# Reordered engine streams and a regrouped ending in a grouped-query attention and int8-FFN kernel

**Trace summary.** The page is one execution under the profiler, slowest core; times in us unless marked ns, Lnnn a source line. Parts: engine busy times, 40 slices in busy tenths (PEclk is TensorE's granted clock), DMA queues, the critical chain, the costliest instruction groups (busy, mean ns, idle before and its releaser), DMA issues.

```text
span 851.4 us, 23731 instructions
## 1 busy us (share of the span) xinstructions
PE 771.7 (91%) x8390; PEld 652.4 (77%) x8390; DVE 635.0 (75%) x1392; ACT 628.7 (74%) x1733; POOL 573.3 (67%) x527
## 2 busy tenths in 40 slices
PE   4899899898999999999999999999999998999882
PEld 3678788686888777878878877888888877888771
DVE  6757577575788778777778777777778767777885
ACT  4688588585778777877778777887778767787772
POOL 4467656785766878677786878677786868576403
PEclk9999999999999999999999999999999999999995
DMA  7246444464444445455544454455554345354300
GB/s 256 54 111 147 96 92 119 98 151 101 98 96 111 115 115 117 101 119 119 115 101 107 110 120 111 103 116 119 118 121 97 98 115 115 77 113 96 81 1 25
DMA packets 56996, 91.02 MB, mean 107 GB/s; under 512 B 12592, under 2 KB 19248, under 8 KB 56880
## 3 DMA queue, kind: packets, MB, share of 16 engines
q1 hardware_dynamic: 53808, 79.02, 40.2%
q0 software_dynamic: 3072, 10.49, 5.0%
HBM read 16.06 MB, written 2.10 MB: 21 GB/s over the span
## 4 chain that ended last, share of the span: by engine, by line
PE 53%; POOL 13%; issue 9%; DMA 8%; DVE 7%; SPq 5%; ACT 5%; ACTq 0%; POOLq 0%; DVEq 0%
PE x_bank L619 15%; PE t_bank L730 9%; PE o_bank L746 8%; PE s_bank L715 8%; PE s_bank L716 6%; DMA qT<-wv 5%; POOL wv L488 4%; PE s_bank L717 3%; SPq L338 3%; ACT prob L1015 2%; DMA swp<-raw 2%; PE t_bank L619 2%; PE ot_bank L794 2%; SPq L312 1%; POOL raw L450 1%
## 5 line engine op out<-in xcount | busy, mean ns | idle before, releaser
L1015 ACT ACTIVATE prob<-s_bank,neg_max 128x384 f32<-128x384 f32 (+3 forms) x512 | 266.5, 530 | 89.0 <-DVE neg_max L1347 88.8
L1347 DVE TENSOR_REDUCE neg_max<-s_bank 128x1 f32<-128x384 f32 (+3 forms) x352 | 216.9, 635 | 94.5 <-PE s_bank L717 92.0
L1336 DVE SCALAR_TENSOR_TENSOR probT<-t_bank,probT 128x512 f16<-128x512 f32 x320 | 215.8, 683 | 27.6 <-ACT probT L1027 24.4
L1027 ACT ACTIVATE probT<-t_bank 128x512 f16<-128x512 f32 x320 | 189.7, 600 | 59.3 <-PE t_bank L730 53.8
L715 PE MATMUL s_bank<-kT,qT 128*128 128x384 f32 (+3 forms) x512 | 195.7, 384 | 25.3 <-DMA qT<-wv 23.0
L730 PE MATMUL t_bank<-ident,prob 128*128 128x128 f32 x1280 | 199.2, 278 | 11.3 <-ACT prob L1015 9.2
L716 PE MATMUL s_bank<-kT,qT 128*128 128x384 f32 (+3 forms) x512 | 166.8, 326 | 0.0
L488 POOL TENSOR_TENSOR wv<-raw,wv 128x512 fp32r<-128x512 f32 x62 | 79.4, 1281 | 123.7 <-ACT wv L983 123.7
L730 PEld LDWEIGHTS t_bank<-ident,prob 128*128 128x128 f32 x1280 | 136.4, 141 | 20.7 <-ACT prob L1015 13.6
L746 PE MATMUL o_bank<-value,probT 128*128 128x64 f16 x3840 | 141.0, 194 | 0.0
L746 PEld LDWEIGHTS o_bank<-value,probT 128*128 128x128 f16 x3840 | 132.5, 99 | 2.3
(11 more groups left out here) (121 smaller groups left out, 975.2 us busy)
## 6 DMA issues: line engine op xcount, KB each, us to landing
qT<-wv SPq DMA_DIRECT2D x248, 128.0 KB, 2.3
swp<-raw SPq DMA_DIRECT2D x320, 64.0 KB, 2.4
kT<-key_pair SPq DMA_DIRECT2D x128, 128.0 KB, 2.4
wg_raw<-in_w_group POOLq DMA_DIRECT2D x16, 384.0 KB, 4.8
wg_raw<-in_w_group POOLq DMA_DIRECT2D x16, 256.0 KB, 4.5
resid<-in_x SPq DMA_DIRECT2D x4, 512.0 KB, 7.9
out<-resid SPq DMA_DIRECT2D x16, 128.0 KB, 2.0
wo_stage<-in_w_out SPq DMA_DIRECT2D x4, 256.0 KB, 3.0
```

The costliest lines, as they stand in the source:

```text
L1015: nc.scalar.activation(prob[:, slot:slot + blocks, h, :], s_bank[G % SCORE_BANKS][:, at * n:(at + 1) * n].rearrange("p (k n) -> p k n", n= ...
L1027: nc.scalar.activation(turned_half[B % TURNED][HI], t_bank[B % TURN_BANKS][:, :], ACT.Copy, scale=PROB_SCALE).then_inc(probT_hi, 1)
L1336: nc.vector.scalar_tensor_tensor(out=turned_half[B % TURNED][LO], in0=t_bank[B % TURN_BANKS][:, :], scalar=PROB_SCALE, in1=turned_half[B % ...
L1347: nc.vector.tensor_reduce(neg_max[:, s % 2, u:u + len(heads)], s_bank[G % SCORE_BANKS][:, 0:len(heads) * n].rearrange("p (h n) -> p h n", ...
```

**Starting point.**

| | us |
|---|---|
| median of 3 runs | 855.2 |
| lowest, highest | 850.78, 858.17 |
| the profiled execution's own time | 853.25 |
| its span in the profile | 851.4 |
| TensorE matmul busy | 771.7 (91%) |
| VectorE busy | 635.0 (75%) |
| ScalarE busy | 628.7 (74%) |
| GpSimd busy | 573.3 (67%) |

**Computes.**

```python
x = x + attn(layernorm(x), Wq, Wk, Wv, Wo)     # x: (4, 512, 256), 32 query heads, 8 key heads, head size 64
x = x + ffn(layernorm(x), weight, w_scale, bias)

def attn(x, Wq, Wk, Wv, Wo):
    q, k, v = heads(x @ Wq), heads(x @ Wk), heads(x @ Wv)
    q, k = apply_rope(q, pos), apply_rope(k, pos)
    k, v = repeat(k, 4), repeat(v, 4)
    scores = where(causal, q @ k.T / sqrt(64), min)
    return (softmax(scores) @ v) @ Wo

def ffn(x, weight, w_scale, bias):
    scale = maximum(max(abs(x), axis=-1), 1e-7) / 127.0
    q = clip(round(x / scale), -128, 127)            # per token
    return ((q @ weight.T) * scale * w_scale + bias).astype(float16)
```

**Patch.** Queries: the two DMAs of the high parts are issued as soon as the high part is there, those of the low parts after it. GpSimd does the second low part ahead of the key sum, the LayerNorm and the scale work. ScalarE does one exponential ahead of `keep_high(s + 1, 0)` and the second Wo part earlier in the step. TensorE and VectorE do the quantised tile's transposition and its clip ahead of score group 7 and its maximum. At the end, ScalarE normalises tile 13, VectorE takes the maxima of the four tiles first and scales in two pairs, and does the second rounding step of tiles 13 to 15, which ScalarE did.

```diff
 def place_queries(s, j):
-                sp.wait_ge(lo_kept, tile_no(s, j) + 1)
                 if s == 1:
                     sp.wait_ge(q_placed[1 - j], 64)
                     sp.wait_ge(q_placed[j], 64)
                 q_hi, q_lo = query_parts(s, j)
+                sp.wait_ge(hi_kept, tile_no(s, j) + 1)
                 for a in range(2):
-                    h = 2 * j + a
-                    rows = slice(64 * a, 64 * a + 64)
-                    sp.dma_start(qT[s % 2][0:64, h, :].bitcast(f32), q_hi[rows, :].bitcast(f32)).then_inc(q_placed[j], 16)
-                    sp.dma_start(qT[s % 2][64:128, h, :].bitcast(f32), q_lo[rows, :].bitcast(f32)).then_inc(q_placed[j], 16)
+                    sp.dma_start(qT[s % 2][0:64, 2 * j + a, :].bitcast(f32),
+                                 q_hi[64 * a:64 * a + 64, :].bitcast(f32)).then_inc(q_placed[j], 16)
+                sp.wait_ge(lo_kept, tile_no(s, j) + 1)
+                for a in range(2):
+                    sp.dma_start(qT[s % 2][64:128, 2 * j + a, :].bitcast(f32),
+                                 q_lo[64 * a:64 * a + 64, :].bitcast(f32)).then_inc(q_placed[j], 16)
...
 # GpSimd, in each step
                 rotate_keys_second(s + 2)
-                rotate_keys_sum(s + 2)
...
-                for f in normalised_tiles(s):
-                    normalise_done(f)
                 for f in biased_tiles(s):
                     add_bias(f)
                     add_residual(f)
+                keep_low(s + 1, 1)
+                rotate_keys_sum(s + 2)
+                for f in normalised_tiles(s):
+                    normalise_done(f)
                 scale_inputs(scaled_tiles(s))
-                keep_low(s + 1, 1)
...
 # GpSimd, after the loop
-            for f in range(LOOP_TILES, LAST_TILE):
-                normalise_done(f)
+            normalise_done(LOOP_TILES)
+            normalise_done(LOOP_TILES + 2)
...
 # TensorE, turn_quant
-                pe.wait_ge(q_ready, f + 1)
+                if f <= LOOP_TILES:
+                    pe.wait_ge(q_ready, f + 1)
+                else:
+                    pe.wait_ge(dve_whole, f - LOOP_TILES)
...
 # TensorE, in each step
                 out_product(s - 1, 3)
+                turn_quant(done_tile(s))
                 scores(s, 7)
-                turn_quant(done_tile(s))
...
 # ScalarE
+            def normalise_done(f):
+
+                act.wait_ge(mean_off_done, 4)
+                act.wait_ge(out_ready, f % LOOP_TILES + 1)
+                nc.scalar.activation(done_xn(f), resid[:, token_tile(f), :], ACT.Identity,
+                                     bias=mean_off[:, f:f + 1], scale=rstd[:, f:f + 1]).then_inc(act_xn_done, 1)
...
                 exponentials(s, 1, 2)
+                exponentials(s, 1, 3)
                 keep_high(s + 1, 0)
-                exponentials(s, 1, 3)
...
                 exponentials(s, 2, 1)
+                if s % 2 == 1:
+                    keep_wo(s + 2)
                 exponentials(s, 2, 2)
...
                 keep_high_keys(s + 2)
-                if s % 2 == 1:
-                    keep_wo(s + 2)
...
                 if s == STEPS:
+                    normalise_done(ACT_TILE)
                     root(4, slice(LAST_TILE, TOK_TILES))
...
-            for f in range(LOOP_TILES, TOK_TILES):
+            round_tile(LOOP_TILES)
+            to_whole(LOOP_TILES)
+            for f in range(LOOP_TILES + 1, TOK_TILES):
                 round_tile(f)
-                to_whole(f)
...
 # VectorE
+            def scale_inputs(tiles):
+
+                dve.wait_ge(amax_done, tiles[-1] + 1)
+                cols = slice(tiles[0], tiles[-1] + 1)
+                nc.vector.tensor_scalar(in_scale[:, cols], in_scale[:, cols], QUANT_EPS, 1.0 / QUANT_MAX,
+                                        ALU.max, ALU.mult).then_inc(in_scale_done, len(tiles))
+                invert_scales(tiles)
+
+            def to_whole(f):
+
+                dve.wait_ge(q_rounded, f + 1)
+                nc.vector.tensor_scalar(qi(f), q_magic(f), ROUND_MAGIC, None, ALU.subtract).then_inc(dve_whole, 1)
...
                     finish_root(3, slice(LOOP_TILES, LAST_TILE))
+                    offset_means(3, slice(ACT_TILE, ACT_TILE + 1))
...
+                keep_quant(done_tile(s))
                 maxima(s, 7)
-                keep_quant(done_tile(s))
...
             absolute_maximum(LOOP_TILES)
+            absolute_maximum(LOOP_TILES + 1)
+            scale_inputs((LOOP_TILES, LOOP_TILES + 1))
             finish_root(4, slice(last, last + 1))
-            scale_input(LOOP_TILES)
...
-            for f in range(LOOP_TILES + 1, TOK_TILES):
-                absolute_maximum(f)
-                scale_input(f)
-                keep_quant(f - 1)
-                scale_product(f - 1)
+            absolute_maximum(LOOP_TILES + 2)
+            absolute_maximum(last)
+            scale_inputs((LOOP_TILES + 2, last))
+            keep_quant(LOOP_TILES)
+            to_whole(LOOP_TILES + 1)
+            to_whole(LOOP_TILES + 2)
+            scale_product(LOOP_TILES)
+            keep_quant(LOOP_TILES + 1)
+            to_whole(last)
+            keep_quant(LOOP_TILES + 2)
+            scale_product(LOOP_TILES + 1)
             keep_quant(last)
+            scale_product(LOOP_TILES + 2)
             scale_product(last)
```

More of the change, by code:

```diff
@@ L43 @@
 LAST_TILE = TOK_TILES - 1
+ACT_TILE = LOOP_TILES + 1
 ROOT_BITS = float(0x5F3759DF)
@@ L194, in attention_ffn_kernel @@
         ffn_done, product_scaled, biased, out_ready = sem("ffn_done"), sem("product_scaled"), sem("biased"), sem("out_ready")
+        act_xn_done, dve_whole = sem("act_xn_done"), sem("dve_whole")
         last_biased, last_ready, stored = sem("last_biased"), sem("last_ready"), sem("stored")
@@ L1408, in absolute_maximum @@
                     dve.wait_ge(last_xn_done, 1)
+                elif f == ACT_TILE:
+                    dve.wait_ge(act_xn_done, 1)
                 else:
-                    dve.wait_ge(xn_done, f + 1)
+                    dve.wait_ge(xn_done, f + 1 if f < ACT_TILE else f)
                 nc.vector.tensor_reduce(in_scale[:, f:f + 1], done_xn(f), AX.X, ALU.max,
```

**Estimate beforehand.** The prediction took TensorE to bound the steps, chiefly by waiting for the placed queries. Its terms, 16 + 2 + 4 = 22 us off 855.2, made 833 us; it said 834 us, range 825 to 845.

**Outcome.** The kernel now needs 5.0% less time.

The changed kernel takes 811.44 us (median of 4 runs, 810.61 to 815.46) against 856.14 us for the kernel before on the same chip (4 runs): the ratio is 0.9497, with a 95% interval of 0.9442 to 0.9551. The profiled execution's span went from 851.4 to 809.3 us.

What follows compares the result with a forecast made beforehand.

Steps and rivals of the forecast that it cites:

- wait for the placed queries: First score product of a step on TensorE: 23.0 us in 16 waits, nearly all exposed to the change, 16 us counted.
- the issues: Two high-part DMAs issued while GpSimd still subtracts: 0.50 + 0.60 = 1.1 us out from behind the low part.
- up to 3 x 4.0 = 12 us: Three early steps, GpSimd waiting for the second Wo part: the earlier copy removes the longest query waits, up to 12 us.
- The discount for waits that come back: Steps: of 23 us exposed, 16 us counted, since part would return as waits for closely handing-over VectorE and ScalarE.
- The other 13 query waits: Score products outside the three early steps: about 11 us shared, 0.85 us each, less than the 1.1 us gained on each.
- The quantised tile: Clip ahead of a maximum: returns 2 us of the FFN product's 8.5 us wait, since score group 7 starts later.
- way to the other side: Exponential before first high part delays GpSimd's chain about 0.7 us a step; 32 steps could lose 0.3 us each, ending at 861.
- The ending: Last tiles, 3.29 us apart: three intervals overlap with maxima first and roundings spread, about 1.3 us less each, 4 us.

**Why the prediction was wrong.**

**What bounded the kernel: right.** The forecast named TensorE as the bound and its wait for the placed queries (the first score product of a step needs their high and low parts landed in qT), 23.0 us before, as the largest gap in the steps. In the changed kernel this wait is 1.9 us. That is the main cause of the measured 43 us: 21.1 us of waits gone, and with them the 7.9 us that TensorE lost at 1.2 GHz behind the longest of them. With ScalarE's second Wo copy moved up alone the kernel took 837.0 us, about 16 us less; with the early DMAs of the high parts alone it took 840.9 us, 12 us less, and the three longest waits went from 4.00, 3.94 and 3.99 us to 2.67, 2.63 and 2.70 us, so the issues gave 1.3 us each where the forecast had 1.1 us. With GpSimd's order undone in the changed kernel it took 815.1 instead of 811.4 us.

**The step that failed first: a wait was counted at its own length.** The forecast took "up to 3 x 4.0 = 12 us" for the three early steps in which GpSimd waited for the second Wo part. Their sum was right, but behind each wait TensorE's granted clock stood at 0.50 for several microseconds: at 103 to 109 us it was busy for 5.29 of 6.00 us at a clock of 0.50. Over the loop this was 7.9 us lost before and 0.0 us after, a term that the sum didn't have. The kernel with only the Wo copy moved shows it: 10.9 us less of waiting, yet about 16 us less time, with the loss to the clock down from 7.9 to 3.4 us. The profile before could have told: its step 2 to 3 took 25.39 us without any query wait, against 22.87 us after the change, and the clock's column of that stretch reads 0.50.

**The discount for waits that come back: wrong.** Of 23 us exposed, the forecast counted 16, because VectorE and ScalarE "hand over closely" and part would return as waits for them. None returned: of TensorE's other waits in the loop none grew, and all 21.1 us were kept. The other 13 query waits were taken at their mean, 0.85 us, below what the early issues give; four of them were longer (1.33, 1.42, 1.44 and 1.92 us), and with the early DMAs alone eight of them still held 2.8 us in all.

**The quantised tile: the term was mis-sized.** Counted was 2 us of 8.5, with a later score group 7 as the reason. Alone, this part took the wait from 8.5 to 2.1 us and the kernel from 853.4 to 846.9 us, 6 us. The later score group cost nothing that shows.

**The exponential moved ahead: told as the risk, in fact both.** The forecast's way to the other side was that it delays GpSimd's chain. Alone on the kernel before, it does: 856.65 us, a ratio of 1.0039 (1.0011 to 1.0067), with query waits grown from 23.0 to 25.4 us and the loss to the lower clock from 7.9 to 14.4 us. But the forecast passed over what this order gives: 18 transpositions had waited 9.2 us for that exponential, and 8.0 us of it went. In the changed kernel, where the queries come early, putting the exponential back behind the high part cost 5 us by the medians (816.9 and 811.4), of which the steps themselves show 16 x 0.22 = 3.5 us, an estimate from two of them (23.18 and 23.19 us instead of 22.96 and 22.97). The same edit has the opposite sign on the two kernels; that the query chain had no slack in one and some in the other is the reading of it, from query waits of 25.4 us in one and 1.9 us in the other.

**The ending: right in kind, the term a little large.** Counted were 4 us, for three distances of 3.29 us between tiles, but only two were that long; the first was 1.25 us. From the start of step 31 to the end, the kernel after takes 42.62 us instead of 45.50, 2.9 us less. No run did this part alone, but all five kernels with the old ending take 45.1 to 46.1 us there, and all three with the new one 42.1 to 42.6 us. The roundings of the last two tiles lie directly behind each other, where tiles had followed at 3.29 us. In the changed kernel GpSimd ends last, at 806.39 us with tile 14, half a microsecond behind VectorE; how much larger the gain could be without that was not tried.

The sum, corrected: 21.1 (query waits) + 7.9 (clock) + 6.4 (FFN product) + 2.9 (ending) + 3.5 (16 waits for the exponential at the 0.22 us that one was worth in the changed kernel) = 41.8 us, beside 42 us between the spans. The last term is an estimate from two steps. What stays rough is how the query waits' gain divides between the parts, as they overlap: each alone gave 16, 12 and 6 us, while undoing the exponential's or GpSimd's order in the full kernel cost 4 to 8 us each, with intervals that touch that of the changed kernel and 1.6 to 1.7 us of the spans' difference ahead of the first steps.

**What to carry to other kernels.**

When the bounding engine waits a few microseconds for a chain that others run, read the granted clock behind the wait as well: here three waits of 4 us and one of 1.9 us cost another 7.9 us. Start each part of a transfer on the semaphore of that part, so that issuing overlaps the arithmetic for the rest: this alone took the wait from 23.0 to 10.8 us. A reordering that feeds one chain at the cost of another can't be judged alone: one edit here cost 0.4% by itself, and gave some 3.5 to 5 us, 0.4 to 0.7%, in the full change.

**What the runs showed of the hardware that was not expected.**

Waits of 1.4 to 1.5 us before a step's first product had either sign for the clock. In the kernel before and in the one with only the quantised tile's part moved, step 18 begins behind a wait of the same length:

```profile
494.53 0.30 PE L715 MATMUL s_bank<-kT,qT 128*128 128x128 f32 x1 [1.42 <-DMA qT<-wv]
```

```profile
492.15 0.30 PE L715 MATMUL s_bank<-kT,qT 128*128 128x128 f32 x1 [1.42 <-DMA qT<-wv]
```

Behind the first the granted clock stays at 1.00, behind the second it is 0.57:

```profile
494.00:500.00 6.00, 5.47 (x59) 4.41 (x59) 3.81 (x8) 3.35 (x14) 4.46 (x4) 1.00 0.79 196
```

```profile
493.00:497.00 4.00, 4.00 (x37) 2.96 (x37) 2.00 (x5) 1.93 (x9) 3.07 (x3) 0.57 0.89 224
```

In the same way the 1.44 us at step 10 of the kernel before left the clock at 1.00, while with the Wo copy moved alone the 1.38 us at that step were followed by a stretch at 0.58 (290 to 294 us), and with the exponential put back in the changed kernel 1.48 us at step 23 were followed by 1.7 us lost. All waits of 1.9 us and more in the loops had the slow stretch behind them: that of 1.92 us, the three of 2.40 to 2.43 us with the exponential moved alone, the three of 2.63 to 2.70 us with the high parts' DMAs alone, and those of about 4 us. Longer waits did not cost more: behind the three of 2.63 to 2.70 us 9.6 us were lost, behind the three of 3.94 to 4.00 us of the kernel before 6.2 us. Why waits of the same length differ was not tested.
